# Softplus in a selective-scan tower: a cubic with its square on ScalarE in place of a quartic on VectorE, and one cast moved to ScalarE

## The chip, the cores and the metric

The kernel runs on the 8 cores of one Trainium2 chip. Each core computes 8 of the 64 images, and no core waits for another. The metric is the device time in microseconds (us) of the slowest core. Every core has five engines that matter here: TensorE (PE in the profile) for matrix products, VectorE (DVE) and ScalarE (ACT) for work on elements, GpSimd (POOL) as a third such engine, and SyncE (SP), which only issues DMAs. Each engine runs its own program in order; they meet at semaphores alone.

## What is computed

The model is a small vision tower: a patch embedding, then a Mamba block forward and backward over the tokens with norms and a feed-forward net, a mixture of experts, a spectral layer and a last elementwise layer. The change is in the Mamba block. Cut to that:

```python
def mamba_block(x, in_w, conv_w, conv_b, xproj_w, dt_w, dt_b, A_log, Dp, out_w):
    xi, z = jnp.split(x @ in_w.T, 2, axis=-1)
    xc = silu(causal_conv(xi, conv_w) + conv_b)
    dbc = xc @ xproj_w.T
    dt = jax.nn.softplus(dbc[..., :r] @ dt_w.T + dt_b)     # r = 8
    Bm, Cm = dbc[..., r:r + n], dbc[..., r + n:]           # n = 16 states
    A = -jnp.exp(A_log)
    # over the tokens t:  h = exp(dt * A) * h + (dt * xc) * B;   y = sum over n of h * C
    y = ys + xc * Dp
    return (y * silu(z)) @ out_w.T

mf = mamba_block(x, *forward weights)
mb = jnp.flip(mamba_block(jnp.flip(x, axis=1), *backward weights), axis=1)
```

softplus(x) is computed as max(x, 0) + log(1 + e), with e = exp(-|x|). The log is taken in two parts: ScalarE's Ln for e above a small edge, and a polynomial of v = min(e, edge) below it, because Ln alone loses relative precision near 1.

## The kernel before, in words

A core's 8 images are taken in 4 pairs, n = 0 to 3. A pair is 394 columns (two images of 197 tokens) on 128 partitions, and the 256 inner channels make two halves, so a state of the scan is a tile of 128x788.

There are three stages. The **token stage** (`tokens`) makes the embedding, pair by pair, and already prepares the first direction of the first pair. The **scan stage** (`layers`) goes through 8 **units** (n, d): pair n, d = 0 forward and d = 1 backward. A unit has 16 **steps** k, one for each state. In step k

- ScalarE makes the decays exp(dt * A) of coming states, two instructions of 128x394 for each state (`decay_half`, L1412). Most lie in PSUM, double-buffered, and a decay of state k+1 may start when the scan of state k is done. States 8 and 9, and states 1 and 2 of d = 1 with n > 0, have theirs in SBUF, made ahead;
- GpSimd makes the drive dt * xc * B of the next state (`drive`, L1578), up to four states ahead of the scan;
- VectorE scans (L1671), then reads out the state before it, that is, multiplies it by C (L1682), which TensorE has spread over the partitions into PSUM (L1258);
- TensorE adds up the read-outs (L1267).

The last stage is the mixture of experts and the spectral layer, which the change does not touch.

While a unit (n, d) is scanned, the next one is prepared in the same steps, by code that each engine calls at fixed k after its own scan work: `project_act`, `project_dve` and `project_pool`. This order is written out by hand. It is:

- step 8: TensorE has put dbc into PSUM bank `M.A`. ScalarE copies out its rank rows (L375). VectorE casts rows 0 to 95 to bf16 into `bc` (L428) and subtracts that from the bank for the remainder `res1` (L433). TensorE then reuses the bank for dt_w.
- steps 9 to 11: ScalarE adds dt_b (L402), takes |x| (L381), Exp (L385), Ln (L387) and Relu (L390).
- steps 11 to 13, VectorE: v = min(e, edge) (L437), then the quartic as three products (L440, L444, L447), then max(Ln, 0) + Relu (L451) and the sum of both parts (L454), which writes dt.
- step 12, ScalarE: copies of the remainder (L394, L395).
- step 13, GpSimd: the third part of `bc` (L412), which waits for L394; a product of a norm of other work (L1593), which waits for an Exp of ScalarE in step 12 (L1471); with d = 0 also a sum (L1605).
- step 14, GpSimd: the drive of state 15, then dt * xc (L417), which waits for L454, and a memset of dt's first token (L419), which the next unit's decays wait for; with d = 1 also an add (L1598). In step 15 comes the next unit's drive of state 0.

Seven units prepare another one. In the order of the program they are called **A** = (0,0), **B** = (0,1), **C** = (1,0), **D** = (1,1), **E** = (2,0), **F** = (2,1) and **G** = (3,0) here, after the unit that is being scanned. A has none of the norms of other work. After the last step of C, E and G (d = 0, n > 0), ScalarE loads another table and does four Gelus for TensorE before it goes on.

Of the kernel before, what the change touches and what calls it, by code (L numbers as in the profile page):

```python
# [44 lines left out]
EDGE = 1.0 / 31.0  # L45
# [142 lines left out]
def scan_front(ctx, nc, S):  # L188
# [3 lines left out]
    def sb(name, shape, dt=F32):  # L192
# [16 lines left out]
        second=2, third=2, dtr=2, dtp=4, dx=4, softplus=8, poly=10, dt=2, dtx=2, copied=4, reset=2,  # L209
# [159 lines left out]
    def project_act(act, n, d, k):  # L369

        if k == 8:
# [4 lines left out]
                .then_inc(s.dtr.sem, 1)  # L376
        elif k == 9:
# [13 lines left out]
        elif k == 12:  # L391
            act.wait_ge(s.res1.sem, s.res1.at(n, d + 1))
            act.wait_ge(s.third.sem, s.third.at(n, d))
            nc.scalar.activation(part2[64:96], res1[64:96], ACT.Copy).then_inc(s.part2.sem, 1)  # L394
            nc.scalar.activation(bc[32:64, d], res1[32:64], ACT.Copy).then_inc(s.second.sem, 1)  # L395

# [25 lines left out]
    def project_dve(dve, n, d, k):  # L422

        step = lambda i: s.poly.at(n, 5 * d + i)
        if k == 8:
            dve.wait_ge(s.xp.sem, s.xp.at(n, d + 1))
            dve.wait_ge(s.cb.sem, s.cb.at(n - 1, NS * (d + 1)))
            nc.vector.tensor_copy(bc[:, d], M.A[0:96, 0:T]).then_inc(s.bc1.sem, 1)  # L428
# [6 lines left out]
        elif k == 11:  # L435
            dve.wait_ge(s.softplus.sem, s.softplus.at(n, 4 * d + 2))
            nc.vector.tensor_scalar(v[:], dtx[:, d], EDGE, None, ALU.min).then_inc(s.poly.sem, 1)  # L437
            dve.wait_ge(s.poly.sem, step(1))
            dve.wait_ge(s.softplus.sem, s.softplus.at(n, 4 * d + 3))
            nc.vector.scalar_tensor_tensor(out=dtx[:, d], in0=v[:], scalar=-4.0 / 3.0, in1=v[:],  # L440
                                           op0=ALU.add, op1=ALU.mult).then_inc(s.poly.sem, 1)
        elif k == 12:
            dve.wait_ge(s.poly.sem, step(2))
            nc.vector.scalar_tensor_tensor(out=dtx[:, d], in0=dtx[:, d], scalar=2.0, in1=v[:],  # L444
                                           op0=ALU.add, op1=ALU.mult).then_inc(s.poly.sem, 1)
            dve.wait_ge(s.poly.sem, step(3))
            nc.vector.scalar_tensor_tensor(out=dtx[:, d], in0=dtx[:, d], scalar=-4.0, in1=v[:],  # L447
                                           op0=ALU.add, op1=ALU.mult).then_inc(s.poly.sem, 1)
        elif k == 13:
# [3 lines left out]
            dve.wait_ge(s.poly.sem, step(5))  # L453
            nc.vector.scalar_tensor_tensor(out=dt[:, d], in0=dtx[:, d], scalar=-0.25, in1=mag[:],  # L454
# [4 lines left out]
    M.project_act, M.project_pool, M.project_dve = project_act, project_pool, project_dve  # L459
    return M  # L460
# [1766 lines left out]
```

## Time and profile before

| | us |
|---|---|
| median of 3 runs | 714.28 (713.84 to 715.53) |
| profiled execution, device time | 714.1 |
| its span, from the first to the last instruction of the slowest core (core 2) | 712.3 |
| spans of the 8 cores | 706.5 to 712.3 |
| VectorE busy on core 2 | 608.9 |
| TensorE busy (matmul) | 539.9 |
| ScalarE busy | 407.2 |
| GpSimd busy | 377.6 |
| scan stage on core 2 | 103 to 550 |

The profiled execution's time is 1.8 us above its span. All times in the rows below count from the start of the span of core 2, the slowest. A busy time is an average over stages with different limits; what sets the time of a stretch is seen from which wait ends last there.

### The profile page before, as it was taken

To read this page: it belongs to the slowest core of one execution; us is meant where nothing else is said; L and a number is where in the kernel's file an instruction comes from. 1 tells how busy PE (TensorE), PEld (TensorE's weight loads), DVE (VectorE), ACT (ScalarE), POOL (GpSimd) and SP (SyncE) were. 2 spreads that over 40 slices of the span, in tenths; PEclk is the share of its full clock that TensorE was granted. 3 is DMA by queue.
4 is the path that set the end of the run, shared out by engine and by line. 5 is a ranking of instruction groups with operands and counts; after the bars stand their busy time and mean duration, and the time that the engine had idled before them with its cause. 6 is when DMAs were issued, how large, how long until landed. Compare 5 with 4: busy or idle time off the path is not lost. (4 is left out here: it accounts for less than half of the span.)

```text
span 712.3 us, 7428 instructions; the slowest of 8 cores (706.5 to 712.3 us)
## 1 busy us (share of the span) xinstructions
PE 539.9 (76%) x2149; PEld 345.8 (49%) x2149; DVE 608.9 (85%) x844; ACT 407.2 (57%) x720; POOL 377.6 (53%) x271
## 2 busy tenths in 40 slices
PE   4858946758858859878859868859677888979846
PEld 4847723325325426435425434424334667868644
DVE  6999459999999998999997999999987677989812
ACT  4224645735746756755756765756723576765713
POOL 2634246468378388668469649648523434333101
PEclk9889988989989999979999999988979998999987
DMA  8610351410510510310410140230000940000031
GB/s 245 210 47 1 96 154 54 124 59 1 135 47 1 138 46 1 137 46 2 122 60 1 52 133 0 80 118 0 0 1 0 299 173 2 0 1 1 1 90 46
DMA packets 13415, 48.55 MB, mean 68 GB/s; under 512 B 1638, under 2 KB 5163, under 8 KB 12478
## 3 DMA queue, kind: packets, MB, share of 16 engines
q1 hardware_dynamic: 12238, 47.29, 21.7%
q10 hardware_dynamic: 1136, 0.79, 0.4%
q8 instruction: 17, 0.28, 0.2%
q14 instruction: 24, 0.20, 0.1%
HBM read 46.01 MB, written 2.06 MB: 67 GB/s over the span
## 5 line engine op out<-in xcount | busy, mean ns | idle before, releaser
L1578 POOL TENSOR_TENSOR mb_rings<-scan 128x788 f32<-128x788 f32 x128 | 228.6, 1801 | 74.4 <-DVE mb_rings L1671 68.4
L1267 PE MATMUL mb_ps<-mb_rings,ident 128*128 128x394 f32 x512 | 216.2, 548 | 3.2 <-DVE mb_yd L1691 2.9
L1671 DVE TENSOR_TENSOR_SCAN mb_rings<-mb_ps,mb_rings 128x788 f32<-128x788 f32 x106 | 189.9, 1792 | 12.0 <-ACT mb_ps L1412 11.7
L1412 ACT ACTIVATE mb_ps<-scan,neg_a 128x394 f32<-128x394 f32 x212 | 117.8, 583 | 130.9 <-DVE mb_rings L1671 130.7
L1267 PEld LDWEIGHTS mb_ps<-mb_rings,ident 128*128 128x128 f32 x512 | 105.0, 211 | 55.2 <-issue 18.1
L1258 PE MATMUL mb_ps<-mb_bc,sel 96*128 96x394 bf16 x128 | 46.3, 361 | 109.4 <-DVE mb_rings L1682 106.4
L1682 DVE TENSOR_TENSOR mb_rings<-mb_rings,mb_ps 128x788 f32<-128x788 f32 x128 | 121.5, 949 | 8.0 <-issue 4.5
L1258 PEld LDWEIGHTS mb_ps<-mb_bc,sel 96*128 96x128 bf16 x128 | 12.6, 98 | 173.7 <-DVE mb_rings L1682 163.6
L1083 POOL TENSOR_TENSOR ex_gl<-mb_rings,ex_gh 128x394 fp32r<-128x394 f32 x31 | 35.3, 1139 | 62.5 <-ACT ex_gh L1077 62.5
L1671 DVE TENSOR_TENSOR_SCAN mb_rings<-scan,mb_rings 128x788 f32<-128x788 f32 x22 | 49.5, 2252 | 0.0
L693 POOL TENSOR_TENSOR tk_pl<-tk_pix,tk_ph 128x392 fp32r<-128x392 f32 x24 | 25.2, 1057 | 41.8 <-ACT tk_ph L654 35.5
L1062 ACT ACTIVATE mb_rings<-mb_ps,cols 128x394 f32<-128x394 f32 x64 | 35.6, 585 | 11.1 <-PE mb_ps L1012 10.9
L412 POOL TENSOR_TENSOR mb_bc<-mb_rest,mb_part 32x394 bf16<-32x394 f32 x8 | 7.4, 926 | 55.0 <-ACT mb_part L394 45.8
L1077 ACT ACTIVATE ex_gh<-mb_rings 128x394 fp32r<-128x394 f32 x31 | 16.5, 531 | 28.8 <-DVE mb_rings L1114 28.5
L1110 DVE TENSOR_SCALAR ex_gh<-mb_rings,ew 128x197 fp32r<-128x197 f32 x48 | 24.6, 554 | 8.3 <-ACT mb_rings L1062 8.2
L1010 PE MATMUL mb_ps<-mb_xh,mb_wh 128*128 128x394 f32 x64 | 28.3, 442 | 2.3 <-ACT mb_rings L1062 2.2
L1010 PE MATMUL mb_conv_ps<-ex_gh,mb_wl 128*128 128x394 f32 x64 | 24.1, 377 | 7.7 <-DVE ex_gl L1118 6.1
L654 ACT ACTIVATE tk_ph<-tk_pix 128x392 fp32r<-128x392 f32 x24 | 12.2, 527 | 29.3 <-PE tk_tok_ps L570 28.7
L417 POOL TENSOR_TENSOR scan<-scan,mb_xc 128x788 f32<-128x788 f32 x8 | 14.8, 1846 | 24.0 <-DVE scan L454 24.0
L1412 ACT ACTIVATE scan<-scan,neg_a 128x394 f32<-128x394 f32 x44 | 25.3, 612 | 0.0
L2037 POOL TENSOR_TENSOR fi_res<-fi_res,h 128x394 f32<-128x394 f32 x3 | 3.1, 1022 | 40.2 <-DVE fi_res L2047 40.2
L1011 PE MATMUL mb_ps<-mb_xl,mb_wh 128*128 128x394 f32 x64 | 22.7, 354 | 0.0
(305 smaller groups left out, 1171.4 us busy)
## 6 DMA issues: line engine op xcount, KB each, us to landing
scan<-b_rows SPq DMA_DIRECT2D x32, 788.0 KB, 6.7
scan<-in_modes_w SPq DMA_DIRECT2D x4, 2048.0 KB
tk_pix<-in_pixels SPq DMA_DIRECT2D x4, 1176.0 KB, 9.4
mw<-in_moe_w SPq DMA_DIRECT2D x2, 1024.0 KB
scan<-in_tok_w SPq DMA_DIRECT2D x3, 384.0 KB, 6.3
mw<-in_taps SPq DMA_DIRECT2D x1, 1024.0 KB
out<-fi_res SPq DMA_DIRECT2D x4, 197.0 KB, 2.7
by_mode<-mx_rows SPq DMA_DIRECT2D x2, 256.0 KB, 2.7
```

Of the source, the lines that this page charges most:

```text
L693: nc.gpsimd.tensor_tensor(pl[:, c], pix[:, 1 - p, c], ph[:, c], ALU.subtract)\
L1010: nc.tensor.matmul(out, high, rows_h, start=first, stop=False)
L1011: nc.tensor.matmul(out, high, rows_l, start=False, stop=False)
L1062: nc.scalar.activation(g[:, (n * N + c) % HELD], up_ps(u), ACT.Gelu, bias=col(S, "moe_b1", c))\
L1083: nc.gpsimd.tensor_tensor(gl[:, (n * N + c) % HELD], g[:, (n * N + c) % HELD], gh[:, (n * N + c) % HELD], ALU.subtract).then_inc(s.low_p.s ...
L1110: ins = nc.vector.tensor_scalar(of(gh, c, b), of(g, c, b), weight(n, c, b), None, ALU.mult)
L1258: nc.tensor.matmul(c_ps[:, 0:T], S.sel[:, NS + k:NS + k + 1].to_broadcast([96, D]), bc[:, d], start=True, stop=True).then_inc(s.cb.sem, 1)
L1267: mm = nc.tensor.matmul(y_ps[:, half, 0:T], S.ident[:], hc[:, k % RING, half], start=(k == 0), stop=(k == NS - 1))
L1412: return nc.scalar.activation(out, dt[:, d, half], ACT.Exp, scale=S.neg_a[:, d, half, k:k + 1])
L1578: nc.gpsimd.tensor_tensor(db[:, k % RING], dtx[:, d], bs[:, k].unsqueeze(1).to_broadcast([P, 2, T]), ALU.mult).then_inc(s.db.sem, 1)
L1671: nc.vector.tensor_tensor_scan(hst[:, k % RING].rearrange("q h t -> q (h t)"), decays.place(S, (n, d, k)), db[:, k % RING].rearrange("q h ...
L1682: nc.vector.tensor_tensor(hc[:, k % RING], hst[:, k % RING], c_ps[:, 0:T].unsqueeze(1).to_broadcast([P, 2, T]), ALU.mult).then_inc(s.hc.se ...
```

## The change

Three things are changed, and the edge and the polynomial with them.

1. The cast to `bc` (L428) is ScalarE's, right behind the copy of the rank rows in step 8; VectorE's subtraction waits for it.
2. The edge goes from 1/31 to 1/40 and the quartic becomes a cubic of the form 0.3242 * ((v - 0.7711)^2 + 2.4903) * v. ScalarE computes the square, with a bias from a [128, 1] tile, in step 12 (`square_act`). VectorE keeps the min in step 11, and in step 13 makes one product ((square + 2.4903) * v) and the sum with the log part.
3. max(Ln, 0) + Relu moves from step 13 to step 12.

So VectorE has per prepared unit the rows min, log part, product, sum, and the subtraction: 5 instructions where 8 stood. ScalarE has two more: a copy of 96x394 from PSUM and a Square of 128x788. A prepared unit occurs eight times, once of them in the token stage.

```diff
-EDGE = 1.0 / 31.0
+EDGE = 1.0 / 40.0
+LOG_SCALE, LOG_SHIFT, LOG_REST = 0.32417043595703454, -0.7710677386096155, 2.4902512143021154
...
@@ project_act, k == 8
             nc.scalar.activation(ranks[96:96 + R + NS], M.A[96:96 + R + NS, 0:T], ACT.Copy)\
                 .then_inc(s.dtr.sem, 1)
+            act.wait_ge(s.cb.sem, s.cb.at(n - 1, NS * (d + 1)))
+            nc.scalar.activation(bc[:, d], M.A[0:96, 0:T], ACT.Copy).then_inc(s.bc1.sem, 1)
...
+    def square_act(act, n, d):
+
+        act.wait_ge(s.poly.sem, s.poly.at(n, 3 * d + 1))
+        act.wait_ge(s.softplus.sem, s.softplus.at(n, 4 * d + 3))
+        nc.scalar.activation(dtx[:, d], v[:], ACT.Square, bias=S.log_shift[:]).then_inc(s.square.sem, 1)
...
@@ project_dve
         if k == 8:
-            dve.wait_ge(s.xp.sem, s.xp.at(n, d + 1))
-            dve.wait_ge(s.cb.sem, s.cb.at(n - 1, NS * (d + 1)))
-            nc.vector.tensor_copy(bc[:, d], M.A[0:96, 0:T]).then_inc(s.bc1.sem, 1)
             dve.wait_ge(s.bc1.sem, s.bc1.at(n, d + 1))
...
             nc.vector.tensor_scalar(v[:], dtx[:, d], EDGE, None, ALU.min).then_inc(s.poly.sem, 1)
-            dve.wait_ge(s.poly.sem, step(1))
-            dve.wait_ge(s.softplus.sem, s.softplus.at(n, 4 * d + 3))
-            nc.vector.scalar_tensor_tensor(out=dtx[:, d], in0=v[:], scalar=-4.0 / 3.0, in1=v[:],
-                                           op0=ALU.add, op1=ALU.mult).then_inc(s.poly.sem, 1)
         elif k == 12:
-            dve.wait_ge(s.poly.sem, step(2))
-            nc.vector.scalar_tensor_tensor(out=dtx[:, d], in0=dtx[:, d], scalar=2.0, in1=v[:],
-                                           op0=ALU.add, op1=ALU.mult).then_inc(s.poly.sem, 1)
-            dve.wait_ge(s.poly.sem, step(3))
-            nc.vector.scalar_tensor_tensor(out=dtx[:, d], in0=dtx[:, d], scalar=-4.0, in1=v[:],
-                                           op0=ALU.add, op1=ALU.mult).then_inc(s.poly.sem, 1)
-        elif k == 13:
             dve.wait_ge(s.softplus.sem, s.softplus.at(n, 4 * d + 4))
             nc.vector.scalar_tensor_tensor(out=mag[:], in0=mag[:], scalar=0.0, in1=dt[:, d],
                                            op0=ALU.max, op1=ALU.add).then_inc(s.poly.sem, 1)
-            dve.wait_ge(s.poly.sem, step(5))
-            nc.vector.scalar_tensor_tensor(out=dt[:, d], in0=dtx[:, d], scalar=-0.25, in1=mag[:],
+        elif k == 13:
+            dve.wait_ge(s.square.sem, s.square.at(n, d + 1))
+            nc.vector.scalar_tensor_tensor(out=dtx[:, d], in0=dtx[:, d], scalar=LOG_REST, in1=v[:],
+                                           op0=ALU.add, op1=ALU.mult).then_inc(s.poly.sem, 1)
+            dve.wait_ge(s.poly.sem, s.poly.at(n, 3 * d + 3))
+            nc.vector.scalar_tensor_tensor(out=dt[:, d], in0=dtx[:, d], scalar=LOG_SCALE, in1=mag[:],
                                            op0=ALU.mult, op1=ALU.add).then_inc(s.dt.sem, 1)
...
@@ tokens, ScalarE, behind project_act 9, 10 and 11
+                        M.square_act(act, 0, 0)
...
@@ layers, ScalarE's unit, behind the decays of the step
+                    if ahead and k == 12:
+                        M.square_act(act, *following(n, d))
```

How the order moves is shown at three places. The first is VectorE in unit A, steps 11 to 13. Before (L1671 are scans, listed by the builder under the name of their instruction class, L1682 read-outs):

```order
L437 TENSOR_SCALAR scan<-scan 128x788
L440 SCALAR_TENSOR_TENSOR scan<-scan 128x788
L1671 SCALAR_TENSOR_TENSOR mb_rings<-mb_ps,mb_rings 128x788
L1682 TENSOR_TENSOR mb_rings<-mb_rings,mb_ps 128x788
L444 SCALAR_TENSOR_TENSOR scan<-scan 128x788
L447 SCALAR_TENSOR_TENSOR scan<-scan 128x788
L1671 SCALAR_TENSOR_TENSOR mb_rings<-mb_ps,mb_rings 128x788
L1682 TENSOR_TENSOR mb_rings<-mb_rings,mb_ps 128x788
L451 SCALAR_TENSOR_TENSOR scan<-scan 128x788
L454 SCALAR_TENSOR_TENSOR scan<-scan 128x788
```

And now, at the same place:

```order
L442 TENSOR_SCALAR scan<-scan 128x788
L1674 SCALAR_TENSOR_TENSOR mb_rings<-mb_ps,mb_rings 128x788
L1685 TENSOR_TENSOR mb_rings<-mb_rings,mb_ps 128x788
L445 SCALAR_TENSOR_TENSOR scan<-scan 128x788
L1674 SCALAR_TENSOR_TENSOR mb_rings<-mb_ps,mb_rings 128x788
L1685 TENSOR_TENSOR mb_rings<-mb_rings,mb_ps 128x788
L449 SCALAR_TENSOR_TENSOR scan<-scan 128x788
L452 SCALAR_TENSOR_TENSOR scan<-scan 128x788
```

Step 11 loses one instruction and step 12 one; step 13 has two as before, but now the product (L449) stands ahead of the sum (L452), and the log part (L445) a step earlier.

The second place is ScalarE in unit B, steps 11 and 12: the Relu, two copies for a norm of other work (L1452, L1463), the decays, the copies of the remainder, and the Ln and Exp of that norm (L1469, L1471). Before:

```order
L390 ACTIVATE scan<-scan 128x788
L1452 ACTIVATE mb_cg<-mb_conv_ps,g_half 128x394
L1463 ACTIVATE mb_sq<-mb_conv_ps 128x394
L1412 ACTIVATE mb_ps<-scan,neg_a 128x394 x2
L394 ACTIVATE mb_part2<-mb_rest 32x394
L395 ACTIVATE mb_bc<-mb_rest 32x394
L1469 ACTIVATE mb_sq<-mb_conv_ps,eps 128x394
L1471 ACTIVATE mb_sq<-mb_sq 128x394
```

Now:

```order
L393 ACTIVATE scan<-scan 128x788
L1453 ACTIVATE mb_cg<-mb_conv_ps,g_half 128x394
L1464 ACTIVATE mb_sq<-mb_conv_ps 128x394
L1413 ACTIVATE mb_ps<-scan,neg_a 128x394 x2
L404 ACTIVATE scan<-scan,log_shift 128x788
L397 ACTIVATE mb_part2<-mb_rest 32x394
L398 ACTIVATE mb_bc<-mb_rest 32x394
L1470 ACTIVATE mb_sq<-mb_conv_ps,eps 128x394
L1472 ACTIVATE mb_sq<-mb_sq 128x394
```

The Square (L404) stands ahead of the four rows behind the decays, two of which GpSimd waits for.

The third place is ScalarE in the token stage, where the first unit is prepared among the work on the third and fourth pair. Before, from the rank copy to the square of a layer norm (L660):

```order
L375 ACTIVATE mb_ranks<-mb_conv_ps 24x394
L394 ACTIVATE mb_part2<-mb_rest 32x394
L395 ACTIVATE mb_bc<-mb_rest 32x394
L402 ACTIVATE scan<-mb_conv_ps,cols 128x394 x2
L381 ACTIVATE scan<-scan 128x788
L385 ACTIVATE scan<-scan 128x788
L387 ACTIVATE scan<-scan,past_edge 128x788
L390 ACTIVATE scan<-scan 128x788
L660 ACTIVATE scan<-tk_cen_ps 128x394
```

Now:

```order
L376 ACTIVATE mb_ranks<-mb_conv_ps 24x394
L379 ACTIVATE mb_bc<-mb_conv_ps 96x394
L397 ACTIVATE mb_part2<-mb_rest 32x394
L398 ACTIVATE mb_bc<-mb_rest 32x394
L411 ACTIVATE scan<-mb_conv_ps,cols 128x394 x2
L384 ACTIVATE scan<-scan 128x788
L388 ACTIVATE scan<-scan 128x788
L390 ACTIVATE scan<-scan,past_edge 128x788
L393 ACTIVATE scan<-scan 128x788
L404 ACTIVATE scan<-scan,log_shift 128x788
L659 ACTIVATE scan<-tk_cen_ps 128x394
```

The cast (L379) stands behind the rank copy here as in every unit, and the Square ahead of the layer norm's square, which TensorE waits for.

## Rows read from the trace of the kernel before

**Rows 1.** Unit C: stretch, length, busy us of PE, PEld, DVE, ACT, POOL, clock, DMA.

```profile
234.00:261.00 27.00, 17.62 (x49) 8.03 (x47) 26.86 (x24) 15.46 (x28) 14.39 (x12) 0.94 0.43 121
```

**Rows 2.** One source line of VectorE: duration in ns, minimum, median, maximum.

```profile
L447 DVE SCALAR_TENSOR_TENSOR scan<-scan x8: 980/1741/1745, 90.6 to 469.7; 128x788 f32<-128x788 f32 x8
```

**Rows 3.** VectorE in unit C: start, duration in us, instruction.

```profile
234.91 0.55 DVE L428 CAST mb_bc<-mb_conv_ps 96x394 bf16<-96x394 f32 x1
235.50 0.56 DVE L433 TENSOR_TENSOR mb_rest<-mb_conv_ps,mb_bc 96x394 f32<-96x394 f32 x1
...
244.30 0.98 DVE L440 SCALAR_TENSOR_TENSOR scan<-scan 128x788 f32<-128x788 f32 x1
245.20 1.79 DVE L1671 TENSOR_TENSOR_SCAN mb_rings<-mb_ps,mb_rings 128x788 f32<-128x788 f32 x1
...
253.02 1.96 DVE L451 SCALAR_TENSOR_TENSOR scan<-scan 128x788 f32<-128x788 f32 x1
...
255.91 1.79 DVE L1671 TENSOR_TENSOR_SCAN mb_rings<-mb_ps,mb_rings 128x788 f32<-128x788 f32 x1
...
261.09 1.80 DVE L1671 TENSOR_TENSOR_SCAN mb_rings<-mb_ps,mb_rings 128x788 f32<-128x788 f32 x1
...
263.67 2.14 DVE L1671 TENSOR_TENSOR_SCAN mb_rings<-scan,mb_rings 128x788 f32<-128x788 f32 x1
267.37 0.97 DVE L1682 TENSOR_TENSOR mb_rings<-mb_rings,mb_ps 128x788 f32<-128x788 f32 x1 [1.56 <-issue]
...
269.72 1.79 DVE L1671 TENSOR_TENSOR_SCAN mb_rings<-scan,mb_rings 128x788 f32<-128x788 f32 x1
```

**Rows 4.** ScalarE in unit C: start, duration, instruction, idle before it.

```profile
234.84 0.49 ACT L375 ACTIVATE mb_ranks<-mb_conv_ps 24x394 f32<-24x394 f32 x1
...
242.30 0.95 ACT L387 ACTIVATE scan<-scan,past_edge 128x788 f32<-128x788 f32 x1
...
247.03 1.10 ACT L1412 ACTIVATE mb_ps<-scan,neg_a 128x394 f32<-128x394 f32 x2 [1.08 <-DVE mb_rings L1671]
...
249.89 0.53 ACT L1471 ACTIVATE mb_sq<-mb_sq 128x394 f32<-128x394 f32 x1
```

**Rows 5.** GpSimd in unit C: the same columns.

```profile
250.56 0.89 POOL L1593 TENSOR_TENSOR mb_cg<-mb_cg,mb_sq 128x394 f32<-128x394 f32 x1 [0.87 <-ACT mb_sq L1471]
...
252.42 1.72 POOL L1578 TENSOR_TENSOR mb_rings<-scan 128x788 f32<-128x788 f32 x1
256.06 1.84 POOL L417 TENSOR_TENSOR scan<-scan,mb_xc 128x788 f32<-128x788 f32 x1 [1.93 <-DVE scan L454]
...
258.09 1.72 POOL L1578 TENSOR_TENSOR mb_rings<-scan 128x788 f32<-128x788 f32 x1
...
260.74 8.26 POOL L1578 TENSOR_TENSOR mb_rings<-scan 128x788 f32<-128x788 f32 x4
```

**Rows 6.** GpSimd at the end of unit B.

```profile
205.59 1.28 POOL L1598 TENSOR_SCALAR mb_cg<-mb_cg,b_half 128x394 f32<-128x394 f32 x1
206.84 1.71 POOL L1578 TENSOR_TENSOR mb_rings<-scan 128x788 f32<-128x788 f32 x1
```

**Rows 7.** VectorE: unit B's scan of state 12, unit C's of state 0.

```profile
193.54 1.79 DVE L1671 TENSOR_TENSOR_SCAN mb_rings<-mb_ps,mb_rings 128x788 f32<-128x788 f32 x1
...
208.59 1.80 DVE L1671 TENSOR_TENSOR_SCAN mb_rings<-mb_ps,mb_rings 128x788 f32<-128x788 f32 x1
```

**Rows 8.** VectorE's scans of states 0 and 1 behind unit D.

```profile
317.93 1.80 DVE L1671 TENSOR_TENSOR_SCAN mb_rings<-mb_ps,mb_rings 128x788 f32<-128x788 f32 x1
...
321.72 1.80 DVE L1671 TENSOR_TENSOR_SCAN mb_rings<-mb_ps,mb_rings 128x788 f32<-128x788 f32 x1 [0.41 <-ACT mb_ps L1412]
```

**Rows 9.** TensorE at the end of the token stage.

```profile
89.61 0.93 PE L622 MATMUL tk_var_ps<-scan,mean 128*128 128x394 f32 x2 [0.59 <-ACT scan L660]
...
96.33 0.82 PE L617 MATMUL tk_cen_ps<-h,center 128*128 128x394 f32 x2
```

**Rows 10.** TensorE at the end of unit D: the adds of one step.

```profile
315.77 2.83 PE L1267 MATMUL mb_ps<-mb_rings,ident 128*128 128x394 f32 x4
```

## What the change will do: the prediction

> **What bounds the kernel now.** I read the busy time by stretch first. In unit C VectorE is busy for 26.86 of 27.00 us, ScalarE for 15.46 and GpSimd for 14.39 [rows 1]: the reader is to see that the scan stage runs at VectorE's pace, so that work taken off VectorE is worth its full slot unless something else comes late. Then the timelines of VectorE, ScalarE and GpSimd side by side, to see what is next. Two things are near.
>
> The first is GpSimd's chain behind L454: dt * xc, the memset, then the drive of the next unit's state 0, which that unit's first scan waits for. Behind C the chain begins at 256.06, the drive ends at 259.81 (258.09 + 1.72), and the scan starts at 261.09, with 1.3 to spare [rows 3, 5]. Behind B an add of 1.28 stands in the chain, the drive ends at 208.55 (206.84 + 1.71), and the scan of state 0 starts at 208.59: nothing to spare [rows 6, 7].
>
> The second is a collision. L447 takes 0.98 at least and 1.74 in most units [rows 2], and L451 took 1.96 in C, with a GpSimd drive running from 252.42 to 254.14 beside it [rows 3, 5]. L451 started at 253.02; had it stood still until the drive was over, it would have ended at 254.14 + 0.98 = 255.12, and it ended at 254.98. A scan out of SBUF does the same: 2.14 at 263.67 against 1.79 [rows 3]. So VectorE instructions with two inputs in SBUF and GpSimd's instructions take turns. The Trainium skill has this as a rule: in "SBUF — State Buffer", section "Who interferes with whom", VectorE and GpSimd share one pair of SBUF ports under an exclusive lock, and the loser stands still for the whole instruction. By it the new product and sum cost GpSimd time as well as VectorE; without it the time would be that of the first rival below. The trace agrees (1.74 and 1.96 against 0.98).
>
> **The change, part by part.** Times are those of unit C, moved. The edge and the coefficients are only numbers and cost nothing.
>
> *The cast.* VectorE saves a slot of 0.59 (234.91 to 235.50) [rows 3]. But ScalarE copies the ranks from 234.84 for 0.49 [rows 4]; a copy of the same kind behind it ends 0.9 to 1.05 after that start (twice 0.49, give or take an overlap), at 235.74 to 235.89, and with a handover below 0.1 the subtraction starts at 235.8 to 235.95 instead of 235.50. That is a loss of 0.3 to 0.45 instead of a gain of 0.59. I take 0.3 for A, B, C, E and G. In D and F the scan behind it waits for GpSimd's port anyway; there it is 0. The bounds per unit are a gain of 0.6 (the copy not late) and a loss of 0.7.
>
> *Step 11.* One product gone: a slot of 0.90 (244.30 to 245.20) [rows 3]. The scan of state 12 starts at 245.20 + 0.30 - 0.90 = 244.60 and ends at 246.39.
>
> *Step 12.* Scan and read-out take 2.58 start to start (261.09 to 263.67) [rows 3]; the log part is requested at 247.18, with GpSimd idle, and has a slot of 0.90. The scan of state 13 starts at 248.08, the product of step 13 is requested at 250.66.
>
> *The square.* No Square of 128x788 with a bias tile is in the trace; the nearest row is Ln of that shape, 0.95 [rows 4], and I take a slot of 0.9 (nothing, if ScalarE's idle 1.08 ahead of the decays covered it; 0.95 at most). It cannot hide, as it stands behind those decays. From the start of the decays to the end of L1471 it was 3.39 (247.03 to 250.42) [rows 4]; now 4.25, from 246.43 to 250.68. VectorE's product does not wait for it: done by 248.5. GpSimd's L1593 does wait for the Exp, and follows it by 0.14: 250.82.
>
> *Step 13, the collision.* The product holds the ports from 250.66 to 251.64; L1593 has them to 252.5; the sum to 253.5; then GpSimd's L1605 (as long as L1593), drive 15 (1.72), and 2.03 from L417 to the drive of state 0 (256.06 to 258.09) [rows 5]. The scan of state 14 starts at 253.4 instead of 255.91: 2.5 gained. But the drive of state 0 now runs from 258.1 to 259.8, and the scan starts at 259.9 instead of 261.09: 1.2 left. If the sum goes ahead of L1593, the chain has the same parts and ends at the same time.
>
> *Behind unit C.* The next drives start 2.65 and 4.4 behind the drive of state 0 (258.09 to 260.74, and 1.72) [rows 5]: the scan of state 1, out of SBUF, asks at 262.5, as the drive of state 2 begins, waits to 264.1 and ends at 265.9, where it ended before (265.81). Its read-out can follow at once; before, it stood until 267.37 behind Gelus and TensorE [rows 3], and that chain starts 2.4 earlier now. The scan of state 2, from SBUF as well, asks at 267.7, 0.1 after another drive took the ports, and starts at 269.25 instead of 269.72. So C gains 0.5; 2.0 if that scan gets the ports first. E is the same. G has no token split between the drives (0.98 shorter), so there the Gelu chain's 2.4 is the gain.
>
> *A* has no norm on GpSimd. Drive 15, 1.72 long, starts 0.7 before the product asks, which waits some 0.95 for it; the scan of state 14, and the next unit's state 0, gain 1.4.
>
> *B, D, F.* In B the scan of state 12 ended at 195.33 [rows 7] and the drive of state 0 at 208.55, 13.22 later. Now that drive ends 4.25 + 0.98 + 0.89 + 0.95 + 1.72 + 2.03 + 1.25 + 1.71 = 13.78 after a scan that ends 0.61 earlier: gain 0.05. D and F start 0.3 better (no loss at the cast), 0.3 at state 0. Behind D the scan of state 1 came 3.79 after state 0's instead of 2.58, last for a norm on ScalarE [rows 8], which starts earlier now: 1.2 more, 1.5 in all. F: 0.6.
>
> *Token stage.* TensorE waited 0.59 for ScalarE's L660 at 89.61 [rows 9], and everything to the end of the stage is queued behind that. The Square stands ahead of L660: a loss of 0.9. What VectorE saves there buys nothing, as L617 at 96.33 follows TensorE's own queue.
>
> **Sum.** 0.9 - 1.4 - 0.05 - 0.5 - 1.5 - 0.5 - 0.6 - 2.4 = -6.05, for the token stage and A to G. Against the profiled execution's 714.1 that is 708.05; that execution is 0.2 under the median of the runs, so I take 708.0 for the median.
>
> **The rivals.**
>
> *Nothing is taken back.* If the copy is not late and the ports don't collide, seven units gain 0.59 + 0.90 + 0.90 = 2.4 each, 16.7 in all, less 0.9: 698.3. For it: VectorE is the bound. Against it: the rows on collisions, and B's 0.04. Half of it could hold if GpSimd's requests fall into gaps: 0.12.
>
> *The chain takes the rest.* If the scans from SBUF behind C and E lose the ports again, ScalarE stays late behind D and F, and G keeps no more than C had at state 0 (1.3), the gain is 1.4 + 0.3 + 0.3 + 1.3 - 0.9 = 2.4, or less where the cast loses 0.45: 712, no change that counts. For it: GpSimd's chain has no gap left in any unit. 0.17.
>
> *TensorE at the lower clock (slower).* At the end of unit D the four adds of a step took 2.83, longer than a scan and a read-out (2.58) [rows 3, 10], where TensorE had idled beside VectorE's products; the mean granted clock of unit C is 0.94 [rows 1], so some steps run at the lower level, 1.2 GHz. If the new bunching of instructions left TensorE there for more steps, each would cost 0.25 and more; from 24 steps on that is the whole gain, and with all 7 x 10 steps behind the products it is 18, less 6: 726. Against it: fewer products in a row, so shorter gaps for TensorE. 0.07.
>
> *ScalarE dear (slower).* In "ScalarE: Activation LUTs", section "Rules for kernel authors", the Trainium skill says to do products on VectorE, where they can be up to about 3 times as fast. As a mechanism here: a Square of 3 x 0.98 = 2.9 would put L1593 2 us later, and the chain of the six units with a norm with it, 12 - 6: 720. The row of the Ln (0.95 against a product's 0.98) speaks against it [rows 3, 4]. 0.03.
>
> **How the numbers follow.** The forecast, with its own bounds (cast 0.15 more in five units; C and E 1.5 better each; square 0 to 0.95), is 704 to 711 and has 0.61. Range 702.5 to 713: it leaves out most of the first rival and the two slow ones. 0.3% is 2.1 us, about what a measurement here can tell from no change. Faster by more than that (below 712.1): 0.61 + 0.12 + a quarter of the second rival, 0.77. Same: 0.13. Slower: 0.10.
>
> **What would show it.** VectorE's subtraction waiting some 0.9 for ScalarE in step 8; products and sums of step 13 with a mean well above 0.98, and L1593 or drive 15 stretched beside them; GpSimd no longer idle ahead of dt * xc, and the scan of state 0 waiting for the drive in B to G; 0.9 more up to the first scan. It is wrong if the product waits for the square, if the copy comes in time, or if VectorE's busy share stays at 99% in unit C while the unit shortens by over 2 us.

## The result, and the profile after

The changed kernel takes 708.08 us (median of 8 executions, 704.75 to 732.69), the kernel before 714.57 beside it (713.58 to 715.53). The ratio is 0.9903, interval 0.9876 to 0.993: 5.0 to 8.9 us faster. In three of the seven executions behind the ratio, the profiled one among them, two or four cores of one die had a lower clock and were some 5 us longer than the rest (709.7 to 710.59 against 704.75 to 706.46); no run shows why, and the rows of after are therefore those of core 2, on the other die, which was also the slowest core of before.

The spans, core by core:

```profile
core 2: 702.9 us, clock 0.915
...
core 7: 708.8 us, clock 0.889
```

Unit C again, first the stretch that answers to [rows 1], then the whole unit (us, then busy us of PE, PEld, DVE, ACT, POOL, clock, DMA):

```profile
234.89:260.21 25.32, 17.89 (x51) 8.81 (x50) 23.38 (x22) 17.31 (x31) 14.41 (x11) 0.91 0.47 119
209.48:260.21 50.73, 39.31 (x125) 21.41 (x124) 47.83 (x40) 32.79 (x57) 35.64 (x24) 0.94 0.24 60
```

The stretch is 1.68 shorter (the unit, 52.50 before, is 1.77 shorter), but VectorE has 3.48 less to do in it (23.38, where 26.86 stood): it now waits. Where it waits is in its timeline, which answers to [rows 3]:

```profile
236.77 0.56 DVE L438 TENSOR_TENSOR mb_rest<-mb_conv_ps,mb_bc 96x394 f32<-96x394 f32 x1 [0.89 <-ACT mb_bc L379]
...
251.50 0.97 DVE L449 SCALAR_TENSOR_TENSOR scan<-scan 128x788 f32<-128x788 f32 x1
252.50 1.55 DVE L452 SCALAR_TENSOR_TENSOR scan<-scan 128x788 f32<-128x788 f32 x1
253.97 1.79 DVE L1674 TENSOR_TENSOR_SCAN mb_rings<-mb_ps,mb_rings 128x788 f32<-128x788 f32 x1
...
260.21 1.80 DVE L1674 TENSOR_TENSOR_SCAN mb_rings<-mb_ps,mb_rings 128x788 f32<-128x788 f32 x1 [1.01 <-POOL mb_rings L1581]
...
262.88 3.30 DVE L1674 TENSOR_TENSOR_SCAN mb_rings<-scan,mb_rings 128x788 f32<-128x788 f32 x1
...
268.34 2.69 DVE L1674 TENSOR_TENSOR_SCAN mb_rings<-scan,mb_rings 128x788 f32<-128x788 f32 x1
```

Three losses are to be seen: a wait of 0.89 for the cast, 0.57 in the sum (1.55, alone 0.98), a wait of 1.01 ahead of the scan of state 0. Behind that, both scans out of SBUF are stretched. GpSimd beside it (answers to [rows 5]):

```profile
251.69 1.52 POOL L1596 TENSOR_TENSOR mb_cg<-mb_cg,mb_sq 128x394 f32<-128x394 f32 x1 [0.87 <-ACT mb_sq L1472]
253.34 1.45 POOL L1608 TENSOR_TENSOR mb_h<-mb_cg 128x394 f32<-128x394 f32 x1
254.75 1.71 POOL L1581 TENSOR_TENSOR mb_rings<-scan 128x788 f32<-128x788 f32 x1
256.43 1.85 POOL L426 TENSOR_TENSOR scan<-scan,mb_xc 128x788 f32<-128x788 f32 x1
258.34 0.11 POOL L428 MEMSET scan<- 128x4 f32 x1
258.46 1.72 POOL L1581 TENSOR_TENSOR mb_rings<-scan 128x788 f32<-128x788 f32 x1
```

From the norm's product (0.89 before, 1.52 now) to the drive of state 0 there is no gap; before, GpSimd had stood idle for 1.93 ahead of dt * xc. And ScalarE (answers to [rows 4]), whose Square stands ahead of the norm's Exp (L1472) that this chain begins with:

```profile
235.73 0.49 ACT L376 ACTIVATE mb_ranks<-mb_conv_ps 24x394 f32<-24x394 f32 x1
236.25 0.49 ACT L379 ACTIVATE mb_bc<-mb_conv_ps 96x394 bf16<-96x394 f32 x1
...
248.32 0.94 ACT L404 ACTIVATE scan<-scan,log_shift 128x788 f32<-128x788 f32 x1
...
251.02 0.53 ACT L1472 ACTIVATE mb_sq<-mb_sq 128x394 f32<-128x394 f32 x1
```

In the token stage TensorE waits 1.42 for ScalarE's square, where it waited 0.59 [rows 9]:

```profile
91.96 0.93 PE L621 MATMUL tk_var_ps<-scan,mean 128*128 128x394 f32 x2 [1.42 <-ACT scan L659]
```

Unit by unit, all cores, worked out from the starts of the scans in the traces. "Token" is from the copy of the rank rows in the token stage to the first scan. A to G is from a unit's scan of state 0 to the next unit's. Each number is the median of the eight cores; single cores of a run differ by up to 2.5 us in D and F, and by up to 3.7 us in other units of some runs (B and C of the changed kernel among them).

| kernel | Token | A | B | C | D | E | F | G |
|---|---|---|---|---|---|---|---|---|
| before | 22.91 | 53.63 | 51.66 | 52.51 | 57.26 | 53.50 | 56.69 | 53.77 |
| changed | 23.73 | 52.54 | 51.40 | 50.75 | 57.30 | 51.25 | 56.18 | 51.21 |
| e1, cast back | 23.74 | 51.83 | 50.95 | 50.36 | 56.46 | 50.83 | 56.43 | 50.83 |
| e2, two products | 22.89 | 52.35 | 51.76 | 50.97 | 56.79 | 52.61 | 56.66 | 52.61 |
| e3, Square late | 23.74 | 51.68 | 51.18 | 49.97 | 56.61 | 52.17 | 56.66 | 51.95 |
| e4, adds later | 23.73 | 52.51 | 50.03 | 51.15 | 55.63 | 51.93 | 55.38 | 52.34 |
| e5, cast first | 23.21 | 52.02 | 50.80 | 50.23 | 56.32 | 50.71 | 56.34 | 50.70 |
| e6, token Square | 23.55 | 52.55 | 51.32 | 50.73 | 56.36 | 51.20 | 57.31 | 51.33 |
| e7, four edits | 23.54 | 50.96 | 49.65 | 49.57 | 56.49 | 50.04 | 56.46 | 50.04 |
| e8, four, cast first | 23.03 | 51.16 | 49.51 | 49.45 | 56.32 | 49.92 | 56.44 | 50.00 |
| e9, token Square later | 22.89 | 50.95 | 49.65 | 49.58 | 56.38 | 50.04 | 56.81 | 50.05 |
| e10, all adds | 23.55 | 50.96 | 49.65 | 49.57 | 55.41 | 50.06 | 55.39 | 50.71 |
| e11, both | 22.90 | 50.97 | 49.64 | 49.57 | 55.48 | 50.71 | 55.38 | 50.72 |

In e5 and e8 the rank copy itself comes 0.52 later, so 23.21 there is the changed kernel's 23.73.

### The profile page after: what moved, and what is told of

Read it like the earlier page. It is cut to its first block and busy times, and to the rows that moved or that the text cites. A ratio compares the mean times of both kernels' runs of the same rounds, so it can differ in the third digit from the quotient of the medians.

```text
span 708.8 us, 7413 instructions; the slowest of 8 cores (701.8 to 708.8 us)
## 1 busy us (share of the span) xinstructions
PE 553.7 (78%) x2149; PEld 353.1 (50%) x2149; DVE 587.1 (83%) x821; ACT 417.3 (59%) x736; POOL 385.1 (54%) x271
## 5 line engine op out<-in xcount | busy, mean ns | idle before, releaser
L1268 PE MATMUL mb_ps<-mb_rings,ident 128*128 128x394 f32 x512 | 227.3, 573 | 4.7 <-DVE mb_yd L1694 3.3
L1268 PEld LDWEIGHTS mb_ps<-mb_rings,ident 128*128 128x128 f32 x512 | 110.2, 221 | 62.6 <-issue 34.2
L1259 PE MATMUL mb_ps<-mb_bc,sel 96*128 96x394 bf16 x128 | 48.2, 376 | 87.6 <-DVE mb_rings L1685 84.5
L1596 POOL TENSOR_TENSOR mb_cg<-mb_cg,mb_sq 128x394 f32<-128x394 f32 x12 | 13.4, 1114 | 17.5 <-ACT mb_sq L1472 16.1
L1013 PE MATMUL mb_conv_ps<-ex_gh,mw_low 128*128 128x394 f32 x64 | 22.8, 356 | 0.0
```

The lines of the kernel that those rows point to most:

```text
L1013: return nc.tensor.matmul(out, low, rows_h, start=False, stop=last)
L1259: nc.tensor.matmul(c_ps[:, 0:T], S.sel[:, NS + k:NS + k + 1].to_broadcast([96, D]), bc[:, d], start=True, stop=True).then_inc(s.cb.sem, 1)
L1268: mm = nc.tensor.matmul(y_ps[:, half, 0:T], S.ident[:], hc[:, k % RING, half], start=(k == 0), stop=(k == NS - 1))
```

## The experiments

My theory: the saved slots of VectorE are taken back at three places, the cast that comes late on ScalarE, the turns that VectorE and GpSimd take, and GpSimd's chain from the norm's product to the drive of state 0. The rival: a unit is as long as VectorE's own list of work. Every kernel was timed in five rounds beside the kernel before (714.5 to 715.4); ratios are to that. The intervals of e1 to e6 all overlap the changed kernel's 0.9876 to 0.993, so their times alone can't be told from it, and what each edit does is read from the table above.

**e1, the cast back on VectorE.**

```diff
-            nc.scalar.activation(bc[:, d], M.A[0:96, 0:T], ACT.Copy).then_inc(s.bc1.sem, 1)
...
+            nc.vector.tensor_copy(bc[:, d], M.A[0:96, 0:T]).then_inc(s.bc1.sem, 1)
```

> The changed kernel with its cast to bc back on VectorE, as it was; all else as changed. My theory: on ScalarE the cast comes behind the copy of the ranks and is late, so it costs VectorE more (a wait of 0.89 ahead of the subtraction) than the slot that it saves (0.59). Step 8 is 4.97 from scan to scan in units A, B, C, E and G of the changed kernel and was 4.60 before; it goes back to 4.60 and every later instruction of the unit moves with it: 5 x 0.37 = 1.9 us faster than the changed kernel. In D and F steps 8 and 9 together are 7.97 in both kernels, so nothing there. The rival theory, that a unit is as long as VectorE's own work: 0.59 more in each of seven units, 4.1 us slower than the changed kernel.

703.78 us, ratio 0.9873 (0.984 to 0.9905). Steps of 4.60 are back, and B, C, E and G are 0.38 to 0.45 shorter than in the changed kernel. A is 0.7 shorter, since its first step (2.99 in the changed kernel) is 2.61 again, which I had not expected. Without that the five units give 2.0, where 1.9 was expected. VectorE does more and the units are shorter: the rival is out for the cast.

**e2, no Square.**

```diff
+            nc.vector.scalar_tensor_tensor(out=dtx[:, d], in0=v[:], scalar=2.0 * LOG_SHIFT, in1=v[:],
+                                           op0=ALU.add, op1=ALU.mult).then_inc(s.square.sem, 1)
...
-        nc.scalar.activation(dtx[:, d], v[:], ACT.Square, bias=S.log_shift[:]).then_inc(s.square.sem, 1)
```

> The changed kernel without the Square on ScalarE: the same cubic as two products on VectorE, ((v - 1.5421) * v + 3.0848) * v, the first in step 11 behind the min, the second in step 13 as now. My theory, that in B to G the end of a unit is set by GpSimd's chain from the norm's product to the drive of state 0, and that two-input VectorE instructions and GpSimd take turns: VectorE's added 0.9 in step 11 delays ScalarE's later work by 0.9, and the missing Square gives 0.94 back, so the norm's product starts where it does now. What changes is only the order in which the two engines take turns (norm's product, product, half sum, sum, drive 15): about 0.45 later for the drive of state 0 in C, E and G and 0.4 in B, D and F; nothing in A, where the product waits for drive 15 anyway; 0.9 back in the token stage. 1.6 us slower than the changed kernel. The rival, VectorE's own work: 0.9 in each of seven units less 0.9 in the token stage, 5.4 us slower.

708.62 us, ratio 0.9921 (0.9909 to 0.9934). VectorE's added instruction costs not 0.9 but 0.36 in B and 0.22 in C, and 0.84 comes back in the token stage. A is 0.2 shorter, but only by its first step (2.62 for 2.99); the rest of it is 0.2 longer. So the rival, 5.4 us slower in all, is out here too. But E and G are 1.4 longer, which I had not expected: their first step, 2.62 in the changed kernel, is 3.2 to 3.8.

**e3, the Square behind the norm's Exp.** VectorE's list stays as it is.

```diff
-                    if ahead and k == 12:
-                        M.square_act(act, *following(n, d))
...
                             inverse_root(LN_F + e, a)
+                    if ahead and k == 12:
+                        M.square_act(act, *following(n, d))
```

> The changed kernel with the Square of step 12 behind the norm's Ln and Exp on ScalarE, in place of ahead of the copies of the remainder. VectorE's list is the same, instruction by instruction. My theory: the norm's Exp ends 0.94 earlier, GpSimd's chain to the drive of state 0 begins 0.94 earlier, and part is lost again since the drive of state 15 and the sum then want the port at the same time: 1.05 gained in C, E and G, 0.6 in B, D and F, nothing in A, 5.0 us faster than the changed kernel. The square is done some 0.05 after VectorE asks for it. The rival, VectorE's own work: no change. A second rival: the product now waits for the square, or the decays of step 13 come late: slower.

707.92 us, ratio 0.9924 (0.9898 to 0.9951), no gain in all where 5.0 was expected, but it tells most. C is 0.78 shorter with an unchanged VectorE, so the chain did set its end; B by 0.22 on the median, 0.55 on four of the cores. A, where I expected nothing, is 0.86 shorter. In A there is no norm, and the third part of bc waits for copies that the Square no longer delays, so the drive of state 15 comes earlier. GpSimd's drive in A of the changed kernel:

```profile
149.50 1.72 POOL L1581 TENSOR_TENSOR mb_rings<-scan 128x788 f32<-128x788 f32 x1
```

VectorE's product beside it, in the same kernel:

```profile
150.11 1.95 DVE L449 SCALAR_TENSOR_TENSOR scan<-scan 128x788 f32<-128x788 f32 x1
```

In e3, GpSimd's drive:

```profile
147.49 1.72 POOL L1581 TENSOR_TENSOR mb_rings<-scan 128x788 f32<-128x788 f32 x1
```

And VectorE's product there:

```profile
148.97 1.07 DVE L449 SCALAR_TENSOR_TENSOR scan<-scan 128x788 f32<-128x788 f32 x1
```

The same instruction takes 1.95 with the drive beside it up to 151.22, and 1.07 with the drive over at 149.21: it stands still until GpSimd is done. What was gained is lost in E and G (0.9 and 0.7 longer), in their first step again, and on four to six of the cores in the step of state 4 too (4.4 to 6.3 for 3.6). VectorE's scans of states 0 and 1 behind D in e3:

```profile
312.58 1.80 DVE L1674 TENSOR_TENSOR_SCAN mb_rings<-mb_ps,mb_rings 128x788 f32<-128x788 f32 x1
...
316.36 1.80 DVE L1674 TENSOR_TENSOR_SCAN mb_rings<-mb_ps,mb_rings 128x788 f32<-128x788 f32 x1 [0.40 <-ACT mb_ps L1413]
```

ScalarE there, the logarithm of a norm that its decays of state 1 are queued behind:

```profile
314.60 0.59 ACT L1470 ACTIVATE mb_sq<-mb_conv_ps,eps 128x394 f32<-128x394 f32 x1 [1.64 <-PE mb_conv_ps L1274]
```

And TensorE, whose means (L1274) that logarithm waits for:

```profile
310.11 0.51 PE L1259 MATMUL mb_ps<-mb_bc,sel 96*128 96x394 bf16 x1 [4.41 <-DVE mb_rings L1685]
310.41 2.83 PE L1268 MATMUL mb_ps<-mb_rings,ident 128*128 128x394 f32 x4
313.04 1.52 PE L1274 MATMUL mb_conv_ps<-mb_sq,mean 128*128 128x394 f32 x2
...
316.38 1.49 PE L1268 MATMUL mb_ps<-mb_rings,ident 128*128 128x394 f32 x4
```

And the clock that TensorE was granted in the three stretches of that kernel (the clock is the number behind the five busy times):

```profile
310.41:313.24 2.83, 2.83 (x6) 1.54 (x6) 2.83 (x3) 1.82 (x4) 2.83 (x3) 0.50 0.00 0
313.04:314.56 1.52, 1.52 (x4) 0.69 (x3) 1.34 (x1) 0.00 (x0) 1.52 (x2) 0.50 0.00 0
316.38:317.87 1.49, 1.49 (x5) 0.58 (x4) 1.49 (x1) 0.36 (x1) 1.49 (x2) 1.00 0.04 11
```

TensorE had been idle for 4.41, and does the adds of a state and the norm's two means at the lower level, 1.2 GHz. The adds take 2.83 where they take 1.49 at 2.4 GHz. So the scan of state 1 starts 3.78 behind that of state 0.

**e4, the add of 1.28 out of the chain.**

```diff
-                    elif k == 14 and d == 1 and n < G - 1:
-                        shift_f(n)
+                    elif k == 10 and d == 0 and n:
+                        shift_f(n - 1)
```

> The changed kernel with one GpSimd instruction moved: the add of 1.28 that stands ahead of the drive of state 0 at the end of B, D and F goes to step 10 of C, E and G, where GpSimd has nothing to do for 6 us. My theory: the scan of state 0 waits 1.45, 1.38 and 1.38 for that drive there, so 1.28 is gained three times, 3.8 us faster than the changed kernel (at least 3.0, if scans behind it wait for drives). The rival, VectorE's own work: no change.

705.57 us, ratio 0.9892 (0.9866 to 0.9918). B is 1.37 shorter: the drive did hold it. C is 0.4 longer, as my place for the add was bad: it ran into VectorE's scan of state 8, out of SBUF (230.31 to 233.05), took 2.67 for its 1.28, and made the drive behind it late:

```profile
231.46 2.67 POOL L1601 TENSOR_SCALAR mb_cg<-mb_cg,b_half 128x394 f32<-128x394 f32 x1
234.10 1.73 POOL L1581 TENSOR_TENSOR mb_rings<-scan 128x788 f32<-128x788 f32 x1
```

D is 0.9 (lowest cores) to 1.7 (medians) shorter and F 0.8, but E and G are longer by 0.7 and 1.1: 0.4 by the add, the rest in the first step (up to 3.3) or the step of state 4 (4.3), by core, as in e3. In sum the units gain 1.6, where 3.8 was expected.

**e5, the cast ahead of the rank copy.**

```diff
+            nc.scalar.activation(bc[:, d], M.A[0:96, 0:T], ACT.Copy).then_inc(s.bc1.sem, 1)
             act.wait_ge(s.dtp.sem, s.dtp.at(n, 2 * d))
             act.wait_ge(b_out.sem, b_out.at(n, d))
             nc.scalar.activation(ranks[96:96 + R + NS], M.A[96:96 + R + NS, 0:T], ACT.Copy)\
                 .then_inc(s.dtr.sem, 1)
-            nc.scalar.activation(bc[:, d], M.A[0:96, 0:T], ACT.Copy).then_inc(s.bc1.sem, 1)
```

> The changed kernel with the two copies of step 8 on ScalarE in the other order: first the cast to bc, then the copy of the ranks. My theory: the cast costs only because it comes second; now it ends 0.52 earlier and so does VectorE's wait (0.89, to about 0.37): step 8 goes from 4.97 to 4.45 in A, B, C, E and G, 5 x 0.52 = 2.6 us faster than the changed kernel; VectorE's list is the same. The first rival, VectorE's own work: no change. A second rival: the copy of the ranks is now 0.5 later, TensorE's product for dt waits for it, and steps 9 to 11 lose what step 8 gains: no change, and steps 10 and 11 longer.

708.81 us, ratio 0.99 (0.9868 to 0.9931). In the trace the units A, B, C, E and G are each 0.5 to 0.6 shorter, 2.7 in sum, as expected; VectorE's wait is 0.27 on core 2 and step 8 takes 4.35. Steps 10 and 11 stay as they were, so the later rank copy costs nothing. Step 9 is 0.12 longer: its scan, out of SBUF and now earlier, meets the end of a drive (1.91 for 1.78).

**e6 and e9, the Square of the token stage later.** In e6 it goes behind the layer norm's square (L659), in e9 (which has the edits of e7 as well) behind the instruction after that, the tokens' square (L642).

```diff
+                    if (n, c) == (1, 4):
+                        M.square_act(act, 0, 0)
...
-                        M.square_act(act, 0, 0)
```

> The changed kernel with the Square of the token stage one place later on ScalarE, behind the layer norm's square that TensorE waits for; the seven units of the scan stage as changed. My theory: TensorE gets that square 0.9 earlier and the first scan comes 0.85 earlier behind the rank copy (23.73 us behind it in the changed kernel on core 2, 22.91 before, 22.9 expected): 0.85 us faster than the changed kernel. The rival: VectorE's product of the token stage then waits for the Square, and VectorE's next work there comes late: no change or slower.

708.1 us, ratio 0.99 (0.9864 to 0.9936). The first scan comes only 0.18 earlier (23.55), where 0.85 was expected. TensorE's wait of 1.42 is 0.58 again, but a second one follows:

```profile
91.75 0.93 PE L621 MATMUL tk_var_ps<-scan,mean 128*128 128x394 f32 x2 [0.58 <-ACT scan L659]
93.06 0.93 PE L611 MATMUL tk_var_ps<-scan,mean 128*128 128x392 f32 x2 [0.39 <-ACT scan L642]
```

> The kernel of four edits (cast back, late Square in A, C, E, G, add of B in C, token Square) with the token stage's Square one more place later on ScalarE, behind the tokens' square for which TensorE's second mean waits. In the run of the token edit alone the first scan came 23.55 behind the rank copy, not 22.9: TensorE's first wait had gone, and a wait of 0.39 stood ahead of its second mean, as the Square delayed the instruction behind it. My theory: the Square now fills the 0.60 in which ScalarE idled there and delays the next logarithm by 0.3: 23.2 behind the rank copy, 0.35 faster than the kernel of four edits. The rival: VectorE's product, queued ahead of VectorE's normalisation, waits for the later Square, and the token stage takes as long as before: no change.

699.56 us, ratio 0.9759 (0.9717 to 0.9802). 22.89: all of the 0.82 is back, more than expected. Both of TensorE's instructions have what they wait for in time:

```profile
90.48 0.93 PE L622 MATMUL tk_var_ps<-scan,mean 128*128 128x394 f32 x2 [0.58 <-ACT scan L662]
91.24 0.82 PE L612 MATMUL tk_var_ps<-scan,mean 128*128 128x392 f32 x2
```

**e7 and e8, the edits together.** e7 has the cast on VectorE, e8 the cast first on ScalarE; the Square is late in A, C, E and G alone, only B's add is moved, to step 12, and the token stage's Square is where e6 has it. The two edits not shown before:

```diff
-                    if ahead and k == 12:
+                    if ahead and k == 12 and d == 1:
                         M.square_act(act, *following(n, d))
...
+                    if ahead and k == 12 and d == 0:
+                        M.square_act(act, *following(n, d))
...
+                    elif (n, d, k) == (1, 0, 12):
+                        shift_f(0)
```

> Four edits to the changed kernel together: the cast back on VectorE; the Square behind the norm's Exp while a d = 0 unit is scanned (A, C, E, G) and where it was while a d = 1 unit is; the add of B moved to step 12 of C, where GpSimd idles and VectorE scans from PSUM (those of D and F stay, since with a shorter D and F the scan behind them waited for TensorE's and ScalarE's norm at the lower clock); the token stage's Square behind the layer norm's square. My theory, by the single runs: cast 5 x 0.37 = 1.85 and 0.38 in the first step, A 0.87, B 1.28, C, E and G 0.8 each, token stage 0.85: 7.6 us faster than the changed kernel. The rival, VectorE's own work: 4.1 us slower (the cast's slot in seven units). A second rival: the gains meet another bound (TensorE's clock) and half is lost: 3.8 faster.

700.27 us, ratio 0.9808 (0.9769 to 0.9848). Token, A, B, C, E and G together are 7.1 us shorter than in the changed kernel (7.6 expected), and the parts add up but for the token stage's, 0.19 in place of 0.85. In B the scan of state 0 now hardly waits:

```profile
205.05 1.80 DVE L1680 TENSOR_TENSOR_SCAN mb_rings<-mb_ps,mb_rings 128x788 f32<-128x788 f32 x1 [0.17 <-POOL mb_rings L1585]
```

> As the kernel of four edits, but with the cast on ScalarE ahead of the copy of the ranks, in place of on VectorE. My theory: step 8 at 4.45 in place of 4.60 in five units, 0.75 better; the first step of A perhaps 0.38 longer, as in the changed kernel: 8.0 us faster than the changed kernel, 0.4 faster than the kernel of four edits. The rival, that VectorE's work alone counts: 4.1 us faster than the kernel of four edits, by the cast's slot of 0.59 in seven units.

701.9 us, ratio 0.9818 (0.9786 to 0.985): the same as e7. B, C and E are 0.12 to 0.14 shorter, A 0.2 longer. Against e7 step 8 saves 0.25 and step 9 loses 0.12, as in e5. With the wait that is left, the slot of 0.59 that VectorE saves is worth 0.12 to 0.14 in a unit.

**e10 and e11, the adds of D and F as well.** e11 has the token Square of e9 too.

```diff
-                    elif k == 14 and d == 1 and n < G - 1:
-                        shift_f(n)
+                    elif k == 12 and d == 0 and n:
+                        shift_f(n - 1)
```

> The kernel of four edits with the adds of D and F moved to step 12 of E and G too, so that no drive of state 0 has an add ahead of it. Theory one, that behind D and F the next bound is TensorE, which runs its adds and the norm's means at the lower clock after its idle time ahead of them, so that ScalarE's logarithm of that norm holds the decays of state 1: D and F end up to 1.3 earlier, and the first step of E and G is 3.0 to 3.8 in place of 2.62; nothing in sum, within 1 us of the kernel of four edits. The rival, that GpSimd's chain is all that counts: D and F 1.3 shorter each, the first steps of E and G at 2.62, 2.6 us faster than the kernel of four edits.

700.37 us, ratio 0.9767 (0.9722 to 0.9812). Between the two theories: D and F are 1.1 shorter, and the first step of E and G is 2.62 on some cores and 2.64 to 3.3 on the others. G's median gives 0.67 back, E's nothing. That leaves 1.5 by the table, which the time does not show. The cores of this one execution show what the first step hangs on. On core 0 TensorE's adds and the norm's means ahead of E take 2.83 and 1.52, and the first step of E is 3.29:

```profile
308.87:311.70 2.83, 2.83 (x6) 1.50 (x6) 2.39 (x3) 2.19 (x5) 2.76 (x4) 0.50 0.89 283
311.50:313.02 1.52, 1.52 (x4) 0.69 (x3) 1.49 (x1) 0.41 (x1) 1.52 (x2) 0.50 0.15 59
```

On core 1 they take 1.49 and 0.93, at a granted clock of 1.00 in place of 0.50, and the first step is 2.62:

```profile
307.64:309.13 1.49, 1.49 (x5) 0.57 (x4) 1.49 (x2) 0.71 (x2) 1.42 (x3) 1.00 0.86 330
309.87:310.80 0.93, 0.93 (x3) 0.56 (x4) 0.48 (x2) 0.93 (x2) 0.93 (x2) 1.00 0.13 36
```

On both TensorE had been idle for 3.51 just before.

> The cast back on VectorE, the Square behind the norm's Exp in A, C, E and G, the adds of B, D and F in step 12 of the unit behind them, and the token stage's Square behind the tokens' square: the two kernels before this one in one. My theory: the token stage gives 0.65 as it did there (22.9 behind the rank copy), D and F stay at 55.4 where they had TensorE in time, and E and G at 50.0 or 50.7: 0.65 faster than the kernel with all adds moved, some 16 us faster than before. The rival: no place of this list adds up with another any more: no difference to either.

699.06 us, ratio 0.976 (0.972 to 0.9801), 14.2 to 20.0 us faster than before; the token stage is as in e9, D and F as in e10. By the medians of the table it gains nothing on e10, as the token stage's 0.65 goes again in E, whose first step is 3.29 on six cores, where it was 2.62 on five in e10. The intervals of e7 to e11 overlap; all five beat the changed kernel's 0.9903 (0.9876 to 0.993).

## Why the prediction came out as it did

The time was forecast at 708.0 and is 708.08. The mechanism held, but that the two numbers meet so closely is luck: the gain that I summed was too small by 1.7 us, the median of the eight was lifted by the four executions of 709.7 and more, and the step to the median went the wrong way (714.28 - 6.05 is 708.2, not 708.0). The range of 704 to 711 is wider above than the bounds named beside it, which come to 1.1 (0.75 for the cast, 0.05 for each of seven Squares).

*The cast.* Right: VectorE waits 0.89 for it in A, B, C, E and G, a loss of 0.37 in each (0.3 taken). D and F lose nothing: step 8 grew from 4.25 to 5.00 in D and step 9 shrank from 3.72 to 2.98. e1 and e5 show it from both sides. That the cast costs more than the slot that it saves is thus shown.

*The square.* It took 0.94 for the 0.9 taken, and the product does not wait for it. GpSimd's product follows the Exp by 0.14, as before.

*The collision.* Right as a mechanism: A in e3 shows it, 1.95 against 1.07. Of the signs named, one came in part: the product is stretched in A alone (elsewhere 0.97), the sum in B to G (1.54 to 1.69). But I let each instruction stand for its whole length. In C the four that take turns (L449, L1596, L452, L1608) go from 251.50 to 254.79, 3.29, where their own lengths sum to 3.73: at each change of hands some 0.15 overlap. So the chain ends earlier than I had it, and the scan of state 0 starts 50.73 behind the unit's begin, not 51.31. The Trainium skill's rule, in "SBUF — State Buffer", section "Who interferes with whom", that the loser stands still for the whole instruction, thus holds in kind, and in size but for these 0.15.

*The chain.* Right: the scan of state 0 waits 1.01 to 1.45 for GpSimd in B to G. e3 (C) and e4 (B) show it by shortening it alone.

*The sizes.* My terms pass from one unit to the next about where the scan of state 3 starts. Counted so, by medians of eight cores, in the order of the sum:

| | Token | A | B | C | D | E | F | G | sum |
|---|---|---|---|---|---|---|---|---|---|
| forecast | +0.9 | -1.4 | -0.05 | -0.5 | -1.5 | -0.5 | -0.6 | -2.4 | -6.05 |
| measured | +0.82 | -1.08 | -0.25 | -0.92 | -0.80 | -1.33 | -1.71 | -2.45 | -7.72 |

The step that failed is "So C gains 0.5 ... E is the same": 0.9 and 1.3 (1.4 each on core 2). Beside the overlaps, the scan of state 2, stretched to 2.69, still ended at 61.5 of the unit, where I had 62.5. The largest single miss is F, 1.1, and D falls short by 0.7; both are answered below. G and the token stage were right; A is short by the 0.38 of its first step, of which the forecast had nothing.

*D's 1.2, and F.* This was right in what it gave on core 2 (3.79 to 2.62) and wrong in two things. First, a row of one core was taken for all: before, the first step behind D was 2.62 to 3.11 on the other seven cores, and behind F, where the forecast had nothing, 2.62 to 3.79 over the eight. By the medians the end of that stall gave 0.24 behind D and 0.56 behind F, which is half of what F was short by; the other half lies inside the unit. Second, the reason. I wrote that the norm on ScalarE "starts earlier now" and the stall behind D goes. In the changed kernel the first step of E is 2.62, but the scan of state 0 had waited 1.38 for GpSimd just before:

```profile
316.64 1.80 DVE L1674 TENSOR_TENSOR_SCAN mb_rings<-mb_ps,mb_rings 128x788 f32<-128x788 f32 x1 [1.38 <-POOL mb_rings L1581]
...
319.26 1.80 DVE L1674 TENSOR_TENSOR_SCAN mb_rings<-mb_ps,mb_rings 128x788 f32<-128x788 f32 x1
```

When that wait is shortened, the stall behind TensorE's means comes back: on every core in e2 and e3 (2.9 to 3.8), on many in e4, e10 and e11 (up to 3.3). In e7, where the wait of 1.38 stands, the first step is 2.62 on all cores, also on those whose adds and means ran at 0.50. One wait covered the other.

*The token stage.* Right in size; of its reason only a part. The Square ahead of L659 is what TensorE waits for first, but with that undone 0.64 of the loss stays (e6), as the next instruction of ScalarE is waited for as well.

*The rivals.* "Nothing is taken back", 698.3, is what e7 to e11 come near (699.06 to 701.9), after the taking back was undone place by place. "The chain takes the rest" (712) did not come. The lower level of TensorE's clock did not take C's gain (C's mean granted clock went from 0.96 to 0.94 on core 2); behind D and F it decides where e3, e4 and e10 stop. "ScalarE dear" did not come either: the Square took 0.94, a product of that shape on VectorE 0.97. In the Trainium skill the factor of 3 that this rival took is for bf16 and a single source ("ScalarE: Activation LUTs", section "Rules for kernel authors"); these tiles are fp32.

## What to carry to other kernels

A slot saved on the busiest engine is worth what the next two engines let through: here from 0.25 (B) to all of the 2.4 (G) in a unit, by place. Before work is moved to an idle engine, look at what is queued behind it there and who waits for that; one place further down the same queue gave 0.8 to 0.9 back in A and C, and two places gave the token stage's whole loss back. Where two waits lie one behind the other, the second is not in the profile until the first is gone. And a wait read on one core is to be looked up on the others before it is put into a sum.

## What the runs showed of the hardware

*Turns.* VectorE's two-input products out of SBUF and GpSimd's tensor products shut each other out, in both directions: 1.95 for 0.97 on VectorE, 1.52 for 0.89 on GpSimd. GpSimd's add of one tensor and a column is shut out too, 2.67 for 1.28, by a scan out of SBUF.

*A start that waits for nothing.* In A of the changed kernel the scan of state 1 starts at 108.62, 0.42 after the last semaphore that VectorE waited for (108.20); before, 0.04 after it. The first step of A is 2.97 to 3.01 in the changed kernel, e3, e4, e5, e6 and e8, which have the same VectorE program, and 2.61 or 2.62 in e1, e2, e7, e9, e10 and e11, where VectorE has one instruction more for each unit. It goes with VectorE's program and not with ScalarE's, which differs between e1 and e2. What it is, no row shows.
